# Shared-MLP half-tiles placed inside the stage of output projections and norms, with two PSUM banks left for that stage and the routing spread over fewer half-tiles

## Chip, cores and metric

The kernel runs on one core of one Trainium2 chip. The metric is device time of one execution in microseconds (us); of several executions the median counts. Engines: TensorE (PE; PEld is its weight load), VectorE (DVE), ScalarE (ACT), GpSimd (POOL), and SyncE (SP), which issues most of the transfers.

## What is computed

```python
x = x + xattn(layernorm(x), ctx, ctx, ...)      # 4 x 512 tokens of 256, 16 heads, dilated segments, sigmoid gate
x = x + ffn(layernorm(x), ...)

def ffn(x, gate_w, base_wgu, base_wd, exp_wgu, exp_wd):      # I = 704, 8 experts, top 2
    base_y = swiglu_mlp(xt, base_wgu, base_wd, I)            # the shared MLP, all 2048 tokens
    probs = softmax(xt @ gate_w)
    topw, topi = top_k(probs, 2); topw = topw / sum(topw)
    out = base_y
    for e in range(8):
        out = out + cw[:, e:e+1] * swiglu_mlp(xt, exp_wgu[e], exp_wd[e], I)
```

The kernel gives each expert only the tokens that are routed to it. fp32 products of the MLPs and of the gate's logits are made from a high and a low part of each operand, so that one product takes three matmuls.

## The kernel before

The 2048 tokens are 8 segments of 256 (`NSEG`) and 16 tiles of 128 (`TILES`). The stages follow each other: input norms and q, k, v, g projections; attention in 12 units; then the stage of interest, the shared MLP with the routing inside it, and 39 expert tiles (`JOBS`). Each engine has one instruction stream, written out by hand and executed in order; semaphores tie the streams together. Nothing is planned at run time but the expert of a tile.

**Stage of projections and norms, step s.** TensorE: `out_project(s)` multiplies the attention output of segment s by Wo (three pairs of matmuls, bank `s % 2`), and `transpose_tokens(s)` transposes the normalised rows (bank `2 + s % 2`); out_project runs two segments ahead. VectorE: `residual1(s)` adds to `x_all` and takes the variance; `token_low2(s-2)` makes the low part of the transposed tokens; `norm2(s-1)` normalises. GpSimd: `rsqrt2` and the low part of one piece of expert weights (`split_low`). ScalarE: `tokens2(s)` makes the high part `x2h` from PSUM, and `split_high` the high part of the same piece of weights. The router's logits (`logits_of(q)`, four groups of two segments) start in this stage.

**Shared MLP.** A tile m has two halves k of the 704 inner columns (384 and 320); H = 2m + k counts them, 0 to 31. TensorE in half H: `up` (12 matmuls, banks 2k and 2k+1), `turn(H-1)` (three transposes into bank 5), `between` (routing), `down(H-2)` (8 or 9 matmuls into bank 4). ScalarE: `silu(H)`, `act_high(H-1)`, sometimes `split_high`. VectorE: `gate(H)` (silu times up), `act_low(H-1)`, every other half `residual` (the sum into `y_s`), then a piece of the routing. Half H's down of k = 0 waits for the residual of two tiles ago.

**Routing** hangs on half numbers: logits (the last group at H = 0), their transposes at 1, VectorE's pieces at H = 2 to 12, then 32 `one_hot` rows, `HOTS` = 3 a half from `HOT_H` = 13, each placed by TensorE in the following half (`place_tokens`), `slot_table` at H = 24, the gathers on GpSimd after it, and at H = 30 the transposes of the first expert tile's tokens. The remaining 18 pieces of expert weights are split at the halves in `BASE_H`.

```python
            for s in range(NSEG):
                transpose_tokens(s, s % 2, next_one=s + 2 < NSEG)
                if s >= 3 and s % 2 == 1:
                    logits_of((s - 3) // 2)
```

Of the kernel before, what the change touches and what calls it, by code (L numbers as in the profile page):

```python
# [18 lines left out]
F32 = mybir.dt.float32  # L19
F32R = mybir.dt.float32r  # L20
# [20 lines left out]
E = 8  # L41
# [19 lines left out]
def build(nc, x, ctx_in, Wq, bq, Wk, bk, Wv, bv, Wg, bg, Wo, bo, gate_w, base_wgu, base_wd,  # L61
# [10 lines left out]
    with es:  # L72
# [119 lines left out]
        zone = Zone(front0, front0 + 8192)  # L192
        logits_t = zone.sb("logits_t", [E, T])
        zone = Zone(front0 + 8192, front0 + FRONT)
        sb = zone.sb
        sg = [sb(f"sg{k}", [P, FA]) for k in range(2)]
        act = [sb(f"act{k}", [P, FA]) for k in range(2)]
        act_h = [sb(f"act_h{k}", [P, FA], F32R) for k in range(2)]
        act_l = [sb(f"act_l{k}", [P, FA], F32R) for k in range(2)]
        y_s = [sb(f"y_s{h}", [P, 2, D]) for h in range(2)]  # L200
        ye = [sb(f"ye{r}", [P, D]) for r in range(DEEP)]
        xg = [sb(f"xg{r}", [P, D]) for r in range(DEEP)]
        xjh = [sb(f"xjh{h}", [P, KD, P], F32R) for h in range(2)]
        xjl = [sb(f"xjl{h}", [P, KD, P], F32R) for h in range(2)]
# [120 lines left out]
        LOGIT_BANK = (5, 6, 7, 6)  # L325
# [356 lines left out]
        def _(sc):  # L682
# [93 lines left out]
            def tokens2(s, h):  # L776

                sc.wait_ge(t2_ps, at(t2_ps, s + 1))
                sc.activation(x2h[:, s, :, :], view(bank[2 + h], KD, SEG), ACT.Copy).then_inc(x2h_rdy, 1)

            sc.wait_ge(gated, UNITS)
# [9 lines left out]

            for q in range(GROUPS - 1):
                logits_out(q)
# [42 lines left out]
            def base_mlp(m):  # L836

                silu(m, 0)
                if m:
                    act_high(m - 1, 1)  # L840
                if m == 0:
                    logits_out(GROUPS - 1)
                if m == TILES - 1:
                    token_high(0, 0)
                for c in base_chunks(2 * m):
                    split_high(c, c % 2, c // 2)
                silu(m, 1)
                act_high(m, 0)
                if m == 2:
                    sc.wait_ge(dif_rdy, 1)  # L850
                    sc.activation(wexp[:, 1, :], wexp[:, 0, :], ACT.Exp).then_inc(ex_rdy, 1)
                for c in base_chunks(2 * m + 1):
                    split_high(c, c % 2, c // 2)

            for m in range(TILES):
                base_mlp(m)
# [21 lines left out]
        def _(pe):  # L878
# [144 lines left out]
            def transpose_tokens(s, h, next_one=True):  # L1023

                if next_one:
                    out_project(s + 2, h)
# [14 lines left out]

            pe.wait_ge(gated, UNITS)
            pe.wait_ge(gwl_rdy, 1)
            for h in range(2):
                out_project(h, h)
            for s in range(NSEG):
                transpose_tokens(s, s % 2, next_one=s + 2 < NSEG)
                if s >= 3 and s % 2 == 1:
                    logits_of((s - 3) // 2)

# [50 lines left out]

            def mlp(m, high, low, slot, before, between=lambda k: None, early=lambda k: None):

                for k in range(2):
                    up(m, k, high, low, slot)
                    early(k)
                    if before is not None or k == 1:
                        turn(m - 1 + k, 1 - k)
                    between(k)
                    if before is not None:  # L1110
                        down(m - 1, k, before)
# [17 lines left out]
            def routing(m):  # L1129

                def between(k):
                    H = 2 * m + k
                    if H == 0:
                        pe.wait_ge(lt_ev, 2)
                        logits_of(GROUPS - 1)
                    if H == 1:
# [5 lines left out]
                    if H == 5:  # L1142
# [4 lines left out]
                    if H == 8:  # L1147
# [12 lines left out]
            pe.wait_ge(x1_rdy, at(x1_rdy, NSEG))  # L1160
            pe.wait_ge(x2l_rdy, at(x2l_rdy, NSEG))
            pe.wait_ge(ring_ld, LOADED)
            for m in range(TILES):
                def tokens(t):
                    return lambda kd: t[:, m // 2, kd, (m % 2) * P:(m % 2 + 1) * P]

                mlp(m, tokens(x2h), tokens(x2l), BASE_SLOT, BASE_SLOT if m else None, routing(m))
# [55 lines left out]
        def _(ve):  # L1223
# [166 lines left out]
            def residual1(s, h):  # L1390

                ve.wait_ge(xo_ps, at(xo_ps, s + 1))
                ve.tensor_tensor(seg_rows(s), seg_rows(s), view(bank[h], 2, D), ALU.add).then_inc(x1_rdy, 1)
                ve.wait_ge(x1_rdy, at(x1_rdy, s + 1))
                variance(seg_rows(s), h, var2)
# [7 lines left out]
            def token_low2(s, h):  # L1403
# [4 lines left out]
                ve.tensor_tensor(rows[0], view(bank[2 + h], KD, SEG), rows[1].bitcast(F32),  # L1408
# [3 lines left out]
            for s in range(NSEG + 2):  # L1412
                if s < NSEG:
                    residual1(s, s % 2)
                if s >= 2:
                    token_low2(s - 2, s % 2)
                if 1 <= s <= NSEG:
                    norm2(s - 1, (s - 1) % 2, (s - 1) // 2)


# [178 lines left out]
            pieces = {2: (route_top,), 3: (route_second_logits, lambda: top_max(1, l2[:, :, :])), 4: (route_second,),  # L1599
                      5: (route_weights,), 6: (route_counts,), 7: (lambda: route_scan(0, 1),),  # L1600
                      8: (lambda: route_scan(2, SCANS - 1),), 9: (route_jobs,), 10: (route_job_experts,),
                      11: (route_places, route_slots), 12: (route_rows,)}
            LAST_HOT = HOT_H - 1 - (-TOPK * NT // HOTS)
            for m in range(TILES):
                for k in range(2):
                    H = 2 * m + k
                    if k == 0 and m >= 2:
                        residual(m - 2)
                    mlp(m, k, first=H == 0)
                    for piece in pieces.get(H, ()):  # L1610
                        piece()
                    if H >= HOT_H:
                        one_hots(H)
                    if H == LAST_HOT + 1:
                        slot_table()
                    if H == 2 * TILES - 2:
                        token_low(0, 0)
# [37 lines left out]
```

## Time and profile before

| | us |
|---|---|
| median of 3 runs | 674.41 (674.26 to 675.18) |
| the profiled execution, its own time | 674.83 |
| its span, first to last instruction | 672.8 |
| TensorE busy | 604.2 |
| VectorE busy | 390.5 |
| ScalarE busy | 257.5 |
| GpSimd busy | 252.8 |

The mean granted clock of TensorE is 0.971 of full speed. The profile is of one execution. Busy time of TensorE is modelled from pipelined matmuls; the distance between the starts of two of them is what one costs. Times in the rows count from the first instruction.

### The profile page before, as it was taken

Reading aid. Unit: us, or ns where it says so; the run is one execution under the profiler, and the core shown is the slowest. Engines: PE = TensorE matmul, PEld = TensorE weight load, DVE = VectorE, ACT = ScalarE, POOL = GpSimd, SP = SyncE. Lnnn points to the kernel's source line nnn. Section 1 sums busy time; section 2 is a strip of 40 time slices with the busy share of each in tenths; the row PEclk is TensorE's granted clock in tenths of the full one; section 3 lists DMA queues with packets and bytes.
Section 4 is the critical chain, followed back from the end, with each engine's and each line's share of the span. In section 5 each row is a group of like instructions: output and inputs, shape, how many; then the busy total and the mean of one; then the engine's idle time right before and its main releaser. Section 6 shows DMA issues by size and latency. Waiting matters only on the chain.

```text
span 672.8 us, 14425 instructions
## 1 busy us (share of the span) xinstructions
PE 604.2 (90%) x4445; PEld 535.3 (80%) x4446; DVE 390.5 (58%) x824; ACT 257.5 (38%) x519; POOL 252.8 (38%) x204
## 2 busy tenths in 40 slices
PE   1999699898998567989999999999999999999993
PEld 1889466656666445889999998999999999999993
DVE  7674588889784794689996443333333333333331
ACT  1554163535454125443333333433333333333331
POOL 5465234453524452333232223333343434334321
PEclk9999799999999888999999999999999999999996
DMA  7798955799985652757554263782736484712211
GB/s 231 268 294 260 260 144 143 196 273 276 287 258 191 189 150 88 261 170 233 182 169 173 87 257 79 283 290 46 270 65 227 103 294 109 227 31 39 39 17 22
DMA packets 68777, 120.76 MB, mean 179 GB/s; under 512 B 8225, under 2 KB 43553, under 8 KB 68737
## 3 DMA queue, kind: packets, MB, share of 16 engines
q1 hardware_dynamic: 58464, 108.42, 50.5%
q0 software_dynamic: 7488, 10.23, 8.9%
q10 hardware_dynamic: 2784, 1.59, 0.9%
q8 instruction: 24, 0.39, 0.3%
q14 instruction: 17, 0.13, 0.1%
HBM read 73.80 MB, written 46.40 MB: 179 GB/s over the span
## 4 chain that ended last, share of the span: by engine, by line
PE 66%; DVE 20%; issue 4%; DMA 2%; SPq 2%; ACT 2%; ACTq 1%; POOL 0%; POOLq 0%; DVEq 0%
PE bank L1068 11%; PE bank L1069 9%; PE bank L1070 9%; PE bank L1096 6%; PE bank L1099 5%; PE bank L1080 5%; PE bank L1098 4%; PE bank L905 4%; DVE nmax L1334 3%; DVE rinv L1358 3%; PE bank L972 3%; DVE xn L1261 2%; PE bank L939 2%; DVE mcol L1344 2%; PE bank L963 2%
## 5 line engine op out<-in xcount | busy, mean ns | idle before, releaser
L1566 DVE TENSOR_TENSOR act<-sg,bank 128x384 f32<-128x384 f32 x110 | 57.2, 520 | 173.1 <-PE bank L1070 152.6
L580 POOL TENSOR_TENSOR hl<-raw,hl 128x768 fp32r<-128x768 f32 x42 | 77.1, 1836 | 136.9 <-ACT hl L740 136.9
L663 POOL DMA_INDIRECT out<-ye,toki x39 | 61.8, 1585 | 164.9 <-ACT ye L822 128.5
L801 ACT ACTIVATE sg<-bank 128x384 f32<-128x384 f32 x110 | 51.1, 464 | 170.8 <-PE bank L1070 170.8
L1096 PE MATMUL bank<-ring,act_h 128*128 (+1 forms) x330 | 102.6, 311 | 5.2 <-DVE y_s L1591 3.9
L1068 PE MATMUL bank<-ring,xjh 128*128 x312 | 104.1, 334 | 3.5 <-issue 3.2
L1070 PE MATMUL bank<-ring,xjh 128*128 x312 | 100.7, 323 | 0.0
L1069 PE MATMUL bank<-ring,xjl 128*128 x312 | 100.5, 322 | 0.0
L1099 PE MATMUL bank<-ring,act_l 128*128 (+1 forms) x330 | 91.1, 283 | 0.0
L808 ACT ACTIVATE act_h<-bank 128x384 fp32r<-128x384 f32 x110 | 54.1, 492 | 77.5 <-PE bank L1080 77.5
L1098 PE MATMUL bank<-ring,act_h 128*128 (+1 forms) x275 | 77.8, 283 | 0.0
L1577 DVE TENSOR_TENSOR act_l<-bank,act_h 128x384 fp32r<-128x384 f32 x110 | 61.2, 556 | 26.9 <-ACT act_h L808 26.7
L760 ACT ACTIVATE pT<-bank 128x512 f32<-128x512 f32 x96 | 50.6, 603 | 63.5 <-PE bank L964 63.5
L1334 DVE TENSOR_REDUCE nmax<-bank 128x2 f32<-128x512 f32 x96 | 61.7, 685 | 14.2 <-PE bank L939 12.9
L1096 PEld LDWEIGHTS bank<-ring,act_h 128*128 128x128 f32 x330 | 63.1, 191 | 6.5 <-DVE y_s L1591 4.8
L1068 PEld LDWEIGHTS bank<-ring,xjh 128*128 128x128 f32 x312 | 58.7, 188 | 8.1 <-issue 6.1
L1099 PEld LDWEIGHTS bank<-ring,act_l 128*128 128x128 f32 x330 | 63.1, 191 | 0.0
L1069 PEld LDWEIGHTS bank<-ring,xjl 128*128 128x128 f32 x312 | 58.8, 189 | 0.0
L1070 PEld LDWEIGHTS bank<-ring,xjh 128*128 128x128 f32 x312 | 58.6, 188 | 0.0
L1080 PE MATMUL bank<-ident,act 128*128 128x128 f32 x330 | 54.0, 272 | 0.3 <-DVE act_l L1577 0.3
L1098 PEld LDWEIGHTS bank<-ring,act_h 128*128 128x128 f32 x275 | 52.7, 191 | 0.0
L963 PE MATMUL bank<-q_st,k_st 128*128 128x256 f32 x192 | 49.8, 294 | 1.5 <-DVE mrow L1353 0.5
(179 smaller groups left out, 1180.4 us busy)
## 6 DMA issues: line engine op xcount, KB each, us to landing
split_tab<-hl SPq DMA_DIRECT2D x28, 704.0 KB, 4.0
ring<-split_tab SPq DMA_DIRECT2D x28, 704.0 KB
raw<-L_ffn_exp_wgu SPq DMA_DIRECT2D x32, 352.0 KB, 4.5
q_st<-qk_tab SPq DMA_DIRECT2D x48, 128.0 KB, 4.1
k_st<-qk_tab SPq DMA_DIRECT2D x96, 64.0 KB, 4.1
split_tab<-hl SPq DMA_DIRECT2D x7, 768.0 KB, 4.4
ring<-split_tab SPq DMA_DIRECT2D x7, 768.0 KB
ring<-split_tab SPq DMA_DIRECT2D x7, 640.0 KB
```

The source lines that it names most:

```text
L580: pool.tensor_tensor(hl[r][:, 1, :], raw[r][:, :], hl[r][:, 0, :].bitcast(F32), ALU.subtract).then_inc(lo_rdy, 1)
L663: pool.indirect_dma_start(out[:, :], bass.IndirectOffsetOnAxis(toki[:, t:t + 1], 0), ye[t % DEEP][:, :], None, compute_op=ALU.add).then_in ...
L963: pe.matmul(o, k_st[u % QBUF][:, hp, keys], q_st[u % QBUF][:, hp, :], start=True, stop=False)
L1068: pe.matmul(o, high(kd), wh, start=(kd == 0), stop=False)
L1069: pe.matmul(o, low(kd), wh, start=False, stop=False)
L1070: last = pe.matmul(o, high(kd), wl, start=False, stop=(kd == KD - 1))
L1080: last = pe.transpose(bank[5][:, b * P:(b + 1) * P], act[k][:, b * P:(b + 1) * P], ident[:, :])
L1096: pe.matmul(y, act_h[k][:, f], wh, start=(k == 0 and b == 0), stop=False)
L1098: pe.matmul(y, act_h[k][:, f], wl, start=False, stop=False)
L1099: last = pe.matmul(y, act_l[k][:, f], wh, start=False, stop=tail)
L1334: ve.tensor_reduce(nmax[u % 2][:, qb, 2 * hp:2 * hp + 2], view(bank[6 + qb], 2, SEG), X, ALU.max, negate=True).then_inc(m_rdy, 1)
L1577: ve.tensor_tensor(act_l[k][:, :], bank[5][:, 0:FA], act_h[k][:, :].bitcast(F32), ALU.subtract).then_inc(al_rdy, 1)
```

## The change

Seven half-tiles of the shared MLP (`EARLY` = 7, H = 0 to 6) are issued in steps 3 to 9 of the stage of projections and norms, on TensorE, ScalarE and VectorE. The MLP uses banks 0 to 5, so the stage keeps bank 6 for out_project and bank 7 for the transposes, one each, and out_project runs one segment ahead. All logits move behind the stage, to H = 7 and 8; the routing's pieces move from H = 2..12 to 10..20, the one-hot rows from 13..23 (three a half) to 21..28 (four a half), the slot table to 29. The 18 pieces of weights are split at halves 7 to 28. The on-chip buffers of the MLP are laid over parts of the first zone that are free earlier.

```diff
-        LOGIT_BANK = (5, 6, 7, 6)
+        LOGIT_BANK = (6, 7, 6, 7)
...
-        BASE_H = [(2 * TILES - 6) * n // (CHUNKS - BASE0 - 1) for n in range(CHUNKS - BASE0)]
+        EARLY = NSEG - 1
+        BASE_H = [EARLY + (2 * TILES - 4 - EARLY) * n // (CHUNKS - BASE0 - 1) for n in range(CHUNKS - BASE0)]
...
-        HOT_H, HOTS = 13, 3
+        HOT_H, HOTS = EARLY + 14, 4
...  ScalarE
-            for s in range(NSEG):
-                tokens2(s, s % 2)
-                if s < MID_CHUNKS:
-                    split_high(MID0 + s, s % 2, (MID0 + s) // 2)
...
+            def base_half(H):
+                m, k = divmod(H, 2)
+                silu(m, k)
+                if H:
+                    act_high((H - 1) // 2, 1 - k)
+                if H in (EARLY + 1, EARLY + 2):
+                    for q in range(2):
+                        logits_out(2 * (H - EARLY - 1) + q)
...
+            for s in range(NSEG + 2):
+                if 1 <= s <= NSEG:
+                    tokens2(s - 1, (s - 1) % 2)
+                if 1 <= s <= MID_CHUNKS:
+                    split_high(MID0 + s - 1, (s - 1) % 2, (MID0 + s - 1) // 2)
+                if s >= 3:
+                    base_half(s - 3)
+            for H in range(EARLY, 2 * TILES):
+                base_half(H)
...  TensorE
             def out_project(s, h):
-                pe.wait_ge(x1_rdy, at(x1_rdy, s - 1))
-                xo = view(bank[h], 2, D)
+                pe.wait_ge(x1_rdy, at(x1_rdy, s))
+                xo = view(bank[6], 2, D)
...
-                pe.wait_ge(x2l_rdy, at(x2l_rdy, s - 1))
-                transposes(bank[2 + h], xn[h]).then_inc(t2_ps, 1)
+                pe.wait_ge(x2l_rdy, at(x2l_rdy, s))
+                transposes(bank[7], xn[h]).then_inc(t2_ps, 1)
...
+            out_project(0, 0)
+            for s in range(NSEG + 2):
+                if s + 1 < NSEG:
+                    out_project(s + 1, (s + 1) % 2)
+                if s >= 3:
+                    base_half(s - 3)
+                if 1 <= s <= NSEG:
+                    transpose_tokens(s - 1, (s - 1) % 2)
+            for H in range(EARLY, 2 * TILES):
+                base_half(H)
...  VectorE
-            pieces = {2: (route_top,), 3: (route_second_logits, lambda: top_max(1, l2[:, :, :])), 4: (route_second,),
+            pieces = {EARLY + n: work for n, work in
+                      {3: (route_top,), 4: (route_second_logits, lambda: top_max(1, l2[:, :, :])), 5: (route_second,),
...
+            for s in range(NSEG + 2):
+                if s < NSEG:
+                    residual1(s, s % 2)
+                if s >= 2:
+                    token_low2(s - 2, s % 2)
+                if 1 <= s <= NSEG:
+                    norm2(s - 1, (s - 1) % 2, (s - 1) // 2)
+                if s >= 3:
+                    base_half(s - 3)
+            for H in range(EARLY, 2 * TILES):
+                base_half(H)
```

## Rows read from the trace of the kernel before

**Rows 1.** Windows of busy time; from:to, length, busy (x instructions), granted clock, DMA share, GB/s.
```profile
221.40:233.68 12.28, 7.51 (x28) 5.81 (x28) 8.21 (x24) 1.89 (x3) 7.22 (x12) 0.88 0.55 180
233.68:262.20 28.52, 19.23 (x70) 11.61 (x71) 22.77 (x50) 8.71 (x15) 12.59 (x12) 0.76 0.49 143
262.20:384.10 121.90, 116.83 (x826) 112.38 (x825) 92.45 (x252) 48.66 (x88) 37.35 (x22) 1.00 0.52 176
268.96:310.79 41.83, 37.91 (x267) 36.82 (x266) 32.79 (x89) 18.68 (x33) 13.39 (x9) 1.00 0.66 222
314.08:358.07 43.99, 42.83 (x299) 40.69 (x298) 42.00 (x126) 14.18 (x27) 12.93 (x7) 1.00 0.62 207
364.43:370.97 6.54, 6.54 (x50) 6.50 (x48) 2.70 (x7) 2.65 (x5) 2.33 (x2) 1.00 0.36 145
384.10:660.00 275.90, 271.13 (x1915) 264.12 (x1913) 103.31 (x237) 99.35 (x233) 93.19 (x72) 1.00 0.49 145
234.30:240.70 6.40, 5.19 (x17) 3.80 (x16) 5.61 (x17) 2.55 (x4) 2.51 (x3) 0.52 0.67 177
```

**Rows 2.** Timeline, one step of the stage on VectorE and GpSimd; start, duration, instruction.
```profile
229.37 0.68 DVE L1393 TENSOR_TENSOR x_all<-x_all,bank 128x512 f32<-128x512 f32 x1
...
231.50 0.69 DVE L1408 TENSOR_TENSOR x2l<-bank,x2h 128x512 fp32r<-128x512 f32 x1
231.61 1.67 POOL L563 TENSOR_TENSOR ring<-raw,ring 128x704 fp32r<-128x704 f32 x1 [1.94 <-ACT ring L730]
232.10 1.65 DVE L1261 TENSOR_SCALAR xn<-x_all,mv,rstd 128x256 f32<-128x256 f32 x2
...
233.68 0.67 DVE L1393 TENSOR_TENSOR x_all<-x_all,bank 128x512 f32<-128x512 f32 x1
```

**Rows 3.** Timeline, the same step on TensorE and ScalarE.
```profile
229.50 0.66 PE L886 MATMUL bank<-ident,xn 128*128 128x128 f32 x4 [2.54 <-DVE xn L1261]
...
230.00 0.60 PE L1019 MATMUL bank<-wo_s,attn 128*128 128x256 f32 x2
...
230.26 0.60 ACT L779 ACTIVATE x2h<-bank 128x512 fp32r<-128x512 f32 x1 [8.24 <-PE bank L886]
...
230.75 0.78 ACT L730 ACTIVATE ring<-raw 128x704 fp32r<-128x704 f32 x1
230.87 0.59 PE L1021 MATMUL bank<-wo_s,attn 128*128 128x256 f32 x2
```

**Rows 4.** Timeline of TensorE, turn, down and the next up after an up.
```profile
366.52 0.49 PE L1080 MATMUL bank<-ident,act 128*128 128x128 f32 x3
366.77 0.36 PE L1096 MATMUL bank<-ring,act_h 128*128 128x256 f32 x1
...
367.92 0.31 PE L1068 MATMUL bank<-ring,x2h 128*128 128x320 f32 x1
```

**Rows 5.** Groups by line; count, busy and mean ns of one, idle before and its releaser.
```profile
L1566 DVE TENSOR_TENSOR act<-sg,bank 128x384 f32<-128x384 f32 x110 | 57.2, 520 | 173.1 <-PE bank L1070 152.6
...
L801 ACT ACTIVATE sg<-bank 128x384 f32<-128x384 f32 x110 | 51.1, 464 | 170.8 <-PE bank L1070 170.8
...
L1577 DVE TENSOR_TENSOR act_l<-bank,act_h 128x384 fp32r<-128x384 f32 x110 | 61.2, 556 | 26.9 <-ACT act_h L808 26.7
```

**Rows 6.** Timelines of ScalarE and TensorE at the start of the shared MLP.
```profile
263.03 1.28 ACT L801 ACT_TABLE_LOAD   x1
```
```profile
264.31 0.40 PE L1037 MATMUL bank<-x2h,gw_h 128*8 128x512 f32 x1
...
267.88 1.15 PE L1139 MATMUL bank<-ident,logits_t 8*128 8x8 f32 x16
```

**Rows 7.** One-hot values by line (ns min/median/max), the indices, and landing of the first gathers.
```profile
L1540 DVE TENSOR_SCALAR val<-iota,posf,wts x32: 285/291/1896, 314.5 to 358.1; 128x40 f32<-128x40 f32 x32
```
```profile
363.65 0.18 DVE L1556 CAST toki<-tokf 128x40 int32<-128x40 f32 x1
```
```profile
DMA to landing us min/median/max: 2.7/3.2/3.7
```

More of the change, by code:

```diff
@@ L197, in build @@
         act = [sb(f"act{k}", [P, FA]) for k in range(2)]
+        xjl = [sb(f"xjl{h}", [P, KD, P], F32R) for h in range(2)]
+        zone = Zone(zone.end, zone.end + KD * D * 4 + 2 * D * 4)
+        ye = [zone.sb(f"ye{r}", [P, D]) for r in range(DEEP)]
+        zone = Zone(zone.end, zone.end + UNITS * SEG * 4)
+        sb = zone.sb
         act_h = [sb(f"act_h{k}", [P, FA], F32R) for k in range(2)]
@@ L200, in build @@
         y_s = [sb(f"y_s{h}", [P, 2, D]) for h in range(2)]
-        ye = [sb(f"ye{r}", [P, D]) for r in range(DEEP)]
-        xg = [sb(f"xg{r}", [P, D]) for r in range(DEEP)]
         xjh = [sb(f"xjh{h}", [P, KD, P], F32R) for h in range(2)]
-        xjl = [sb(f"xjl{h}", [P, KD, P], F32R) for h in range(2)]
+        zone = Zone(zone.end, front0 + FRONT)
+        logits_t = zone.sb("logits_t", [E, T])
+        xg = [zone.sb(f"xg{r}", [P, D]) for r in range(DEEP)]
         NT = 2 * NSEG
@@ L778, in tokens2 @@
                 sc.wait_ge(t2_ps, at(t2_ps, s + 1))
-                sc.activation(x2h[:, s, :, :], view(bank[2 + h], KD, SEG), ACT.Copy).then_inc(x2h_rdy, 1)
-            sc.wait_ge(gated, UNITS)
-            for s in range(NSEG):
-                tokens2(s, s % 2)
-                if s < MID_CHUNKS:
-                    split_high(MID0 + s, s % 2, (MID0 + s) // 2)
+                sc.activation(x2h[:, s, :, :], view(bank[7], KD, SEG), ACT.Copy).then_inc(x2h_rdy, 1)
             def logits_out(q):
@@ L790, in logits_out @@
                     .then_inc(lt_ev, 1)
-            for q in range(GROUPS - 1):
-                logits_out(q)
             def silu(m, k):
@@ L834, in mlp @@
                 act_high(m, 0)
[L836 to L843, printed above, removed]
-                    token_high(0, 0)
[L845 to L849, printed above, removed]
+            def base_half(H):
[6 more added lines that the diff above has]
+                        logits_out(2 * (H - EARLY - 1) + q)
+                if H == 2 * TILES - 2:
+                    token_high(0, 0)
+                if H == EARLY + 6:
                     sc.wait_ge(dif_rdy, 1)
                     sc.activation(wexp[:, 1, :], wexp[:, 0, :], ACT.Exp).then_inc(ex_rdy, 1)
-                for c in base_chunks(2 * m + 1):
+                for c in base_chunks(H):
                     split_high(c, c % 2, c // 2)
-            for m in range(TILES):
-                base_mlp(m)
+            sc.wait_ge(gated, UNITS)
+            for s in range(NSEG + 2):
[7 more added lines that the diff above has]
+                base_half(H)
             def expert_tile(t, r):
@@ L1021, in out_project, with transpose_tokens @@
                 pe.matmul(xo[:, 1, :], group1, wo_s[:, 1, :], start=False, stop=True).then_inc(xo_ps, 1)
-            def transpose_tokens(s, h, next_one=True):
-                if next_one:
-                    out_project(s + 2, h)
+            def transpose_tokens(s, h):
                 pe.wait_ge(xn2_rdy, s + 1)
-                pe.wait_ge(x2l_rdy, at(x2l_rdy, s - 1))
-                transposes(bank[2 + h], xn[h]).then_inc(t2_ps, 1)
+                pe.wait_ge(x2l_rdy, at(x2l_rdy, s))
+                transposes(bank[7], xn[h]).then_inc(t2_ps, 1)
             def logits_of(q):
@@ L1040, in logits_of @@
                 last.then_inc(lt_ps, 1)
[L1042 to L1049, printed above, removed]
             ring_row = ring[:, :, :].rearrange("p r f -> p (r f)")
@@ L1100, in down, with half @@
                 last.then_inc(dn_ps, 1)
+            def half(m, k, high, low, slot, before, between=lambda k: None, early=lambda k: None):
+                up(m, k, high, low, slot)
+                early(k)
+                if before is not None or k == 1:
+                    turn(m - 1 + k, 1 - k)
+                between(k)
+                if before is not None:
+                    down(m - 1, k, before)
             def mlp(m, high, low, slot, before, between=lambda k: None, early=lambda k: None):
                 for k in range(2):
[L1105 to L1111, printed above, removed]
+                    half(m, k, high, low, slot, before, between, early)
             def tile_tokens(t, r):
@@ L1132, in between @@
                     H = 2 * m + k
[L1133 to L1136, printed above, removed]
+                    if H == EARLY:
+                        pe.wait_ge(gwl_rdy, 1)
+                    if H in (EARLY, EARLY + 1):
+                        for q in range(2 * (H - EARLY), 2 * (H - EARLY) + 2):
+                            if q >= 2:
+                                pe.wait_ge(lt_ev, q - 1)
+                            logits_of(q)
+                    if H == EARLY + 2:
                         pe.wait_ge(lt_ev, GROUPS)
@@ L1141, in between @@
                         last.then_inc(lg_ps, 1)
-                    if H == 5:
+                    if H == EARLY + 6:
                         pe.wait_ge(m_in, 1)
@@ L1146, in between @@
                         pe.matmul(bank[7][:, P:2 * P], ones[:, :], mem, start=True, stop=True).then_inc(pre_ps, 1)
-                    if H == 8:
+                    if H == EARLY + 9:
                         pe.wait_ge(pre_ev, 1)
@@ L1159, in _, with base_half @@
             BASE_SLOT = place_of(0) * SET
[L1160 to L1163, printed above, removed]
+            def base_half(H):
+                m, k = divmod(H, 2)
                 def tokens(t):
                     return lambda kd: t[:, m // 2, kd, (m % 2) * P:(m % 2 + 1) * P]
-                mlp(m, tokens(x2h), tokens(x2l), BASE_SLOT, BASE_SLOT if m else None, routing(m))
+                pe.wait_ge(x2l_rdy, at(x2l_rdy, m // 2 + 1))
+                half(m, k, tokens(x2h), tokens(x2l), BASE_SLOT, BASE_SLOT if m else None, routing(m))
+            pe.wait_ge(gated, UNITS)
+            pe.wait_ge(ring_ld, LOADED)
+            out_project(0, 0)
[8 more added lines that the diff above has]
+                base_half(H)
             needs = [pe.alloc_register(f"need{h}") for h in range(2)]
@@ L1392, in residual1 @@
                 ve.wait_ge(xo_ps, at(xo_ps, s + 1))
-                ve.tensor_tensor(seg_rows(s), seg_rows(s), view(bank[h], 2, D), ALU.add).then_inc(x1_rdy, 1)
+                ve.tensor_tensor(seg_rows(s), seg_rows(s), view(bank[6], 2, D), ALU.add).then_inc(x1_rdy, 1)
                 ve.wait_ge(x1_rdy, at(x1_rdy, s + 1))
@@ L1407, in token_low2 @@
                 rows = [t[:, ds(s, 1), :, :].rearrange("p u k t -> p (u k) t") for t in (x2l, x2h)]
-                ve.tensor_tensor(rows[0], view(bank[2 + h], KD, SEG), rows[1].bitcast(F32),
+                ve.tensor_tensor(rows[0], view(bank[7], KD, SEG), rows[1].bitcast(F32),
                                  ALU.subtract).then_inc(x2l_rdy, 1)
             ve.wait_ge(xbo_rdy, NSEG)
[L1412 to L1418, printed above, removed]
             SCANS = (NT - 1).bit_length()
@@ L1604, in _ @@
[L1604 to L1617, printed above, removed]
+            pieces = {EARLY + n: work for n, work in
+                      {3: (route_top,), 4: (route_second_logits, lambda: top_max(1, l2[:, :, :])), 5: (route_second,),
+                       6: (route_weights,), 7: (route_counts,), 8: (lambda: route_scan(0, 1),),
+                       9: (lambda: route_scan(2, SCANS - 1),), 10: (route_jobs,), 11: (route_job_experts,),
+                       12: (route_places, route_slots), 13: (route_rows,)}.items()}
@@ new lines, in _, with base_half @@
+            LAST_HOT = HOT_H - 1 - (-TOPK * NT // HOTS)
+            def base_half(H):
+                m, k = divmod(H, 2)
+                if k == 0 and m >= 2:
+                    residual(m - 2)
+                mlp(m, k, first=H == 0)
+                for piece in pieces.get(H, ()):
+                    piece()
+                if H >= HOT_H:
+                    one_hots(H)
+                if H == LAST_HOT + 1:
+                    slot_table()
+                if H == 2 * TILES - 2:
+                    token_low(0, 0)
```

7 lines of the change are left out of this document (1 added, 6 removed).

## The prediction

> **What bounds the kernel now.** I read the page first for the engines' shares, then the windows of busy time by stage, then the timeline of the stage that the change rebuilds, then the timelines of the shared MLP, and last the groups by line for durations that I need as prices.
>
> The windows [rows 1] split the run into regimes. In the stage of projections and norms (221.40 to 262.20) nothing is full: VectorE is busy 22.77 of 28.52 us in its larger part, TensorE 19.23, and TensorE's mean granted clock there is 0.76, which is a mix of the two levels, 2.4 and 1.2 GHz. The shared MLP (262.20 to 384.10, 32 half-tiles in 121.90 us) is close to TensorE's own time, but not at it: a tile free of routing takes 6.54 us, 3.27 us a half, so 32 halves need 104.6. The rest is routing: its own matmuls, and waits for VectorE, which is busy 42.00 of 43.99 us while it makes the one-hot rows. The experts (from 384.10 on) are TensorE alone, 271.13 of 275.90 us. So whatever moves the start of the experts moves the end by the same amount, and the sum below is for that start.
>
> The timeline of the stage [rows 2] shows its beat. VectorE goes from residual1 (229.37) to the next (233.68) in 4.31 us; it carries the step, and 1.65 us of it is a normalise that stood behind GpSimd's 1.67 us split (its two halves wait until GpSimd is through at 233.28). TensorE does its transposes and three pairs of out_project in between [rows 3] and has time over. That free time is what the change wants to use.
>
> **The change, part by part.** Arithmetic removed: none. The work is the same; order and banks change.
>
> *Steps 0 to 2* of the new stage hold no half-tile. residual1 already sets their pace, so they end where they do now, at 233.68. With one bank for out_project instead of two, out_project(s+1) waits for residual1(s), but VectorE only wants it a step later: nothing.
>
> *Steps 3 to 6, half-tiles 0 to 3.* Here I follow the three queues in the order in which they are issued. TensorE: out_project(s+1), half(s-3), transposes(s-1). ScalarE: tokens2(s-1), split_high, silu(s-3), act_high. VectorE: residual1(s), variance, token_low2, norm2, gate(s-3), act_low. ScalarE's silu stands behind tokens2(s-1), which waits for the transposes that TensorE issues after the whole half-tile. VectorE's gate needs that silu; residual1(s+1) stands behind gate and act_low; and out_project(s+2), which is ahead of the next half-tile on TensorE and has one bank, needs residual1(s+1). That closes a ring through three engines, in which nothing overlaps: residual1 0.68 [rows 2], three pairs of out_project 1.30 (two starts 0.87 apart are two pairs) [rows 3], up 2.09 (from 364.43, where the tile's window begins) and turn with down 1.40 [rows 1, 4], transposes 0.66, a handover of 0.10, tokens2 0.49 and split 0.78 [rows 3], silu 0.46, gate 0.52, act_low 0.56 [rows 5]. That is 9.0 us a step at full clock, where the step now is 4.3 and the half-tile 3.3 beside it. The odd halves are 0.44 shorter (a tile is 6.54 = 3.49 + 3.05). Step 3 has no turn, down or act_low (-1.96), its out_project stands behind transposes(1) (+0.1), and it pays the load of the Silu table, 1.28 [rows 6], which now falls in the ring: 8.5. Step 4 has no down yet (about 1.1 of the 1.40): 7.5. Steps 5 and 6: 9.0 and 8.6. Together 33.6, to 267.3.
>
> *Steps 7 to 9, half-tiles 4 to 6.* out_project has ended, so up runs ahead. In step 7 the down waits for the y residual behind VectorE's residual1 and variance (2.13), token_low2 (0.6), norm2 (0.7) and itself (0.4); then down, transposes, tokens2, silu, gate, act_low follow, 4.0: 7.9. Step 8 has the latter alone, 4.0. Step 9 ends with token_low2, a residual and a down, 2.1. Half-tile 7 can start at 281.3 at full clock.
>
> *The clock.* The ring holds about 26 us of TensorE's work from step 3 to 9. Bounds: nothing at 1.00; 26/0.76 - 26 = 8 at the mean of the stage now [rows 1]. The window from 234.30 to 240.70 was granted 0.52, thus nearly all at 1.2 GHz, and what TensorE did up to 233.68 is the same in both kernels, so I expect that fall again: it doubles some 3.3 us of matmuls in step 3. I take 5 in all: 286.3. The Trainium skill (TensorE: Matmul & The Clock Gate, "Part 1: The HAM clock gate") says that activity releases the throttle; by it, the added matmuls would hold the full clock and the sum would be 5 less. The ring leaves TensorE at work for about 5.4 of 9.0 us, no denser than now.
>
> *Half-tiles 7 to 9* carry all four groups of logits. Six matmuls of 512 columns take 1.39 (0.174 us per 384 columns by the twelve of up [rows 4, 6]), four groups 5.6, the sixteen small transposes 1.1 [rows 6]. Today two groups lie in the stage's free time. logits_out now stands behind act_high in the same half, and TensorE waits for it ahead of down: once act_high and one copy (1.3), once act_high and two (1.8). With 3 halves at 3.27: 19.6, to 305.9.
>
> *Half-tiles 10 to 20* hold the routing pieces that 2 to 12 hold now, which took 41.83 [rows 1]. The loads and splits of the remaining 18 pieces of weights are moved from halves 0 to 26 onto 7 to 28, so ten instead of eight splits fall near these halves. Each can hold VectorE for 1.6 (a val row took 1.896 instead of 0.285 [rows 7]); most hides: +1.0, so 42.8, to 348.7.
>
> *Half-tiles 21 to 28* make 32 one-hot rows, four a half. Now first to last takes 43.99, with seven splits [rows 1]: 7 x 1.6 = 11.2 is blocking, 11 halves of gate, act_low and residual at 1.13 are 12.5, and 20.3 is left, 0.635 a row. New: 8 x 1.13 + 20.3 + six splits x 1.6 = 39.0, and 3.3 from half 21 to its first row, as 310.79 to 314.08 now: the last row is at 391.0. TensorE would need 8 x 3.27 + about 6.4, less than that: the fewer steps are paid by VectorE.
>
> *The table of slots, gather, first expert.* Now the indices stand at 363.8 [rows 7], 5.7 after the last row, and the first gather is used at half 30, with 10 us to spare. New, they stand about 2.6 after the last row (no split in between), the first gather lands 3.9 later (0.2 and at most 3.7 [rows 7]): 6.5. TensorE reaches that wait after 4.4 (matmuls of the rows 0.9, down 1.15, up 2.09, turn 0.25), so it waits 2.1. Then a down and an odd half, 4.2. The experts start at 391.0 + 6.5 + 4.2 = 401.7.
>
> SP's and GpSimd's queues keep their order: a half-tile issues nothing on GpSimd, and stores of y come behind the token stores as before. Stores and loads have a step of 9 us where they had 4.3, so nothing is late there. The ends of the experts are untouched.
>
> Sum: 401.7 against 384.1 is +17.6 us. The profiled execution took 674.83, so 692.4; the median of the runs shown is 0.42 lower, so **692.0**. Differences under about 0.2% (1.3 us) can't be told from no change.
>
> **The rivals.**
>
> *Faster: the half-tiles fit in the gaps.* If the ring does not close and the stage is limited by TensorE's total work, it grows by about 7.7 us (22.9 of matmuls into some 15 idle), and the rest loses seven halves at the mean 3.81 and gains 4.2 for logits: 262.2 + 7.7 + 121.9 - 26.7 + 4.2 = 369.3, or 372 where VectorE's chain decides: 662. For it: TensorE's free time. Against: the order of the queues. It decides from the point where half-tile 7 starts before 281.3 + 5 - 17.6 = 268.7, thus where a step with a half takes under 5 us.
>
> *The stage at 5.9 us a step.* If only the silu's place did not matter and VectorE's work (4.3 + 1.3) set the beat, half 7 would start near 271; the routing behind it is unchanged: about 677.
>
> *Ring as said, full clock and half the later costs:* no clock term, and 3 us less for waits at logits and gather: 684.
>
> *Ring, and low clock through it all:* up to 20 us for the 26 of matmuls instead of 5; at half that, and with each split fully on the path, 700.
>
> The Trainium skill (Perfetto Trace Analysis, "Matmuls") says that independent groups should rotate through PSUM banks, so that emptying one overlaps the next. By it the loss sits in the single out_project bank: with two, out_project(s+1) would not wait for residual1(s), and the step would fall toward 6 us. No row of this case shows a half-tile beside it.
>
> **How the numbers follow.** Forecast 0.50 (687 to 697), 684 0.17, 700 0.14, 677 0.10, 662 0.09. The low end takes in the 684 case and stops short of the two lower ones: 680; the high end 701. Faster 0.09, within 0.2% 0.02, slower 0.89.
>
> **What would show it.** In the profile after: residual1's starts 8 to 10 us apart from step 3 to 6; silu right behind the weight split; VectorE idle ahead of gate, released by silu; TensorE idle ahead of out_project, released by residual1; a table load of 1.28 in the stage; low clock near 234 to 241; the first one-hot row near 352 and the last near 391; a wait of about 2 us for the first gather; experts from about 402, and as long as before. I am wrong if residual1's steps are under 6 us, if the routing from half 7 on takes much under 110 us, or if the experts change.

## The result: 2.7% slower, and the profile after

The changed kernel takes 694.35 us in the median (691.73 to 695.39, 4 runs) against 674.79 for the kernel before on the same chip: ratio 1.0273, interval 1.0245 to 1.0301. Forecast was 692.0, range 680 to 701. The profiled execution took 695.10 us, its span is 693.2; before they were 674.83 and 672.8, so 20.3 us lie between the two profiled executions.

From the first part of the page of the changed kernel, busy time of each engine:

```profile
PE 611.2 (88%) x4445; PEld 542.0 (78%) x4446; DVE 383.5 (55%) x824; ACT 256.1 (37%) x519; POOL 253.0 (36%) x204
```

The count of TensorE's matmuls and of VectorE's instructions is what it was; the work is the same. Of the 20.4 us by which the span grew, TensorE is busy 7.0 (611.2 against 604.2, the same matmuls at a lower clock) and idle 13.4. Windows of busy time of the changed kernel, cut close to where the sum of the prediction cut them (columns as in [rows 1]; half-tile 21 starts at 353.76, the first one-hot row at 358.59):

```profile
234.09:289.14 55.05, 39.24 (x197) 35.69 (x198) 25.71 (x68) 14.07 (x27) 12.61 (x12) 0.81 0.24 77
289.14:308.34 19.20, 16.63 (x113) 12.84 (x111) 3.88 (x9) 6.93 (x13) 4.99 (x3) 1.00 0.35 120
308.34:353.50 45.16, 39.21 (x265) 37.80 (x264) 33.02 (x87) 19.73 (x34) 16.61 (x10) 0.96 0.69 228
358.59:395.00 36.41, 34.98 (x242) 32.79 (x240) 36.08 (x118) 11.53 (x22) 11.10 (x6) 1.00 0.49 173
404.76:680.62 275.86, 270.96 (x1916) 264.22 (x1915) 103.49 (x237) 99.37 (x233) 93.48 (x73) 1.00 0.48 145
```

The experts start at 404.8 instead of 384.1 and last exactly as long as before (275.86 against 275.90 in [rows 1]). All of the change is ahead of them. Steps 3 to 9 with half-tiles 0 to 6 take 55.05 us (first line). In that stretch TensorE is busy 39.24 us, VectorE 25.71 and ScalarE 14.07: nobody is full, which is how a ring looks in windows.

The ring itself can be read from the chain of work that ended last. Here is step 6 of the changed kernel, from one residual1 to the next (start, us, engine, tile, line; in order of time):

```profile
263.66 0.60 DVE x_all L1404
...
264.31 0.70 PE bank L1020 x2
265.01 0.64 PE bank L1021 x2
265.65 0.85 PE bank L1022 x2
266.51 0.27 PE bank L1057
...
269.22 0.33 PE bank L1069 x3
...
270.51 0.45 PE bank L887 x4
...
271.48 0.62 ACT ring L734
272.10 0.30 ACT ring L737
272.40 0.34 ACT sg L796
...
273.17 0.21 DVE act L1570
273.39 0.47 DVE act_l L1579
273.85 0.61 DVE x_all L1404
```

residual1 (L1404), out_project (L1020 to 1022), up (L1057), turn (L1069), down (left out), the transposes (L887), tokens2 and the split (L734, L737), silu (L796), gate (L1570), act_low (L1579), and residual1 again: the links named in the prediction, each starting where the last one ends or after a short piece that the chain calls issue. In step 3 the load of the Silu table lies in it as well:

```profile
241.70 1.28 ACT L796 ACT_TABLE_LOAD   x1
```

The waits of TensorE and of VectorE in the changed kernel, the first from half-tile 4 on and the second from step 3 to 9 (instruction <- releaser: us in total, times, longest):

```profile
PE bank L1085 <- DVE y_s L1593: 9.3, 5, 3.1
PE bank L1110 <- DMA xg<-xn_tab,toki: 1.6, 1, 1.6
PE bank L1136 <- ACT logits_t L787: 1.5, 1, 1.5
...
PE bank L1036 <- ACT logits_t L787: 1.0, 1, 1.0
```
```profile
DVE act L1568 <- ACT sg L796: 27.3, 6, 6.1
```

VectorE stands 27.3 us in six waits for silu. And the ring costs more than its own links. Timeline of TensorE and windows of 2 us around step 4 of the changed kernel:

```profile
244.72 1.22 PE L1020 MATMUL bank<-wo_s,attn 128*128 128x256 f32 x2 [4.35 <-DVE x_all L1404]
...
253.80 0.70 PE L1020 MATMUL bank<-wo_s,attn 128*128 128x256 f32 x2 [3.40 <-DVE x_all L1404]
```
```profile
244.00:246.00 2.00, 1.28 (x3) 1.10 (x4) 1.68 (x7) 0.00 (x0) 0.00 (x0) 0.65 0.61 197
246.00:248.00 2.00, 2.00 (x7) 1.65 (x7) 1.45 (x4) 0.00 (x0) 0.69 (x1) 0.50 0.00 0
248.00:250.00 2.00, 2.00 (x16) 1.99 (x16) 0.00 (x0) 0.00 (x0) 0.00 (x0) 0.99 0.35 131
```

TensorE idles for 4.35 us until residual1 releases it, and comes back to 1.2 GHz: its granted clock, 1.00 from 242 to 244, is 0.50 just when it has work again, and full only from about 248 on. The idle time of 3.40 us ahead of 253.80 is followed by the same about 1 us after TensorE has come back (0.50 from 256 to 258).

### The profile page after: what moved, and what is told of

Read it like the earlier page. It is cut to its first block, busy times and chain, and to the rows that moved or that the text cites. A ratio compares the mean times of both kernels' runs of the same rounds, so it can differ in the third digit from the quotient of the medians.

```text
span 693.2 us, 14457 instructions
## 1 busy us (share of the span) xinstructions
PE 611.2 (88%) x4445; PEld 542.0 (78%) x4446; DVE 383.5 (55%) x824; ACT 256.1 (37%) x519; POOL 253.0 (36%) x204
## 4 chain that ended last, share of the span: by engine, by line
PE 66%; DVE 18%; issue 4%; DMA 3%; ACT 3%; SPq 2%; ACTq 1%; POOL 1%; POOLq 0%; DVEq 0%
PE bank L1057 10%; PE bank L1058 9%; PE bank L1059 9%; PE bank L1085 5%; PE bank L1088 5%; PE bank L1069 4%; PE bank L1087 4%; PE bank L906 3%; DVE nmax L1345 3%; DVE rinv L1369 3%; PE bank L973 2%; PE bank L940 2%; DVE mcol L1355 2%; PE bank L887 2%; PE bank L964 2%
## 5 line engine op out<-in xcount | busy, mean ns | idle before, releaser
L796 ACT ACTIVATE sg<-bank 128x384 f32<-128x384 f32 x110 | 51.1, 464 | 170.2 <-PE bank L1059 170.1
L1057 PE MATMUL bank<-ring,xjh 128*128 x312 | 104.1, 334 | 3.1 <-issue 2.9
L1579 DVE TENSOR_TENSOR act_l<-bank,act_h 128x384 fp32r<-128x384 f32 x110 | 61.1, 556 | 26.4 <-ACT act_h L803 26.2
L1057 PEld LDWEIGHTS bank<-ring,xjh 128*128 128x128 f32 x312 | 58.7, 188 | 7.5 <-issue 5.5
L1069 PE MATMUL bank<-ident,act 128*128 128x128 f32 x330 | 54.2, 273 | 1.6 <-DVE act_l L1579 1.3
```

What stands on the lines that cost most here:

```text
L1057: pe.matmul(o, high(kd), wh, start=(kd == 0), stop=False)
L1069: last = pe.transpose(bank[5][:, b * P:(b + 1) * P], act[k][:, b * P:(b + 1) * P], ident[:, :])
L1579: ve.tensor_tensor(act_l[k][:, :], bank[5][:, 0:FA], act_h[k][:, :].bitcast(F32), ALU.subtract).then_inc(al_rdy, 1)
```

## Experiments

Times of experiments stand beside the kernel before on their own chip. Each expectation was written before its run.

**1. The half-tile's ScalarE work ahead of tokens2 and the split.**

```diff
             for s in range(NSEG + 2):
+                if s >= 3:
+                    base_half(s - 3)
                 if 1 <= s <= NSEG:
                     tokens2(s - 1, (s - 1) % 2)
                 if 1 <= s <= MID_CHUNKS:
                     split_high(MID0 + s - 1, (s - 1) % 2, (MID0 + s - 1) // 2)
-                if s >= 3:
-                    base_half(s - 3)
```

> The changed kernel with one edit on ScalarE: in each step of the stage its half-tile work (silu, act_high) is issued ahead of tokens2 and split_high, so the silu no longer stands behind the transposes that TensorE issues after the half-tile. Theory (the ring through ScalarE's order): gate and act_low can run while TensorE is at its turn, down and transposes; a step of 3 to 6 goes from 9.9 us (mean of residual1's starts from 234.09 to 273.77 in the changed kernel) to about 5.8, half-tile 7 starts near 272 instead of 289, and the total is about 678 (673 to 683). Rival (the single out_project bank is the loss, the silu's place is not): at most 3 us better, 691 or more. Rival (all of the loss sits in the routing that came later): unchanged, about 694.

Measured: 676.88 us, ratio 1.0024 (1.0002 to 1.0046); expected 678. residual1 in this kernel, and its windows from step 3 to half-tile 7:

```profile
246.17 0.68 DVE L1404 TENSOR_TENSOR x_all<-x_all,bank 128x512 f32<-128x512 f32 x1
...
251.92 0.68 DVE L1404 TENSOR_TENSOR x_all<-x_all,bank 128x512 f32<-128x512 f32 x1
```
```profile
235.80:270.67 34.87, 30.65 (x197) 28.23 (x198) 28.97 (x68) 15.19 (x27) 12.86 (x12) 1.00 0.41 124
```

Steps of 5.5 us in the mean (235.80 to 257.85 are four) instead of 9.9, the clock at 1.00 instead of 0.81, half-tile 7 at 270.7 instead of 289.1. No arithmetic, bank or wait count differs from the changed kernel; one place in one queue was worth 17.5 us by the medians and 16.8 by the ratios to the kernel before, with the low clock that went with the ring. Both rivals fall. A shorter ring is left: in step 5 the chain of waits goes from residual1 (246.25) through out_project (to 248.47), up (to 250.55), turn, act_high and act_low to the next residual1 (252.00), 5.75 us. VectorE itself is busy 19.87 of the 22.05 us of the four steps, so little more can be had there.

**2. Only the split out of the ring.**

```diff
                     tokens2(s - 1, (s - 1) % 2)
-                if 1 <= s <= MID_CHUNKS:
-                    split_high(MID0 + s - 1, (s - 1) % 2, (MID0 + s - 1) // 2)
                 if s >= 3:
                     base_half(s - 3)
+                if 1 <= s <= MID_CHUNKS:
+                    split_high(MID0 + s - 1, (s - 1) % 2, (MID0 + s - 1) // 2)
```

> The changed kernel with one edit on ScalarE: split_high of the weights is issued last in each step, after silu and act_high, instead of between tokens2 and silu. Theory (every term between the transposes and residual1 is in the ring): the 0.78 us of the split leave four steps, 3.1 us, total about 691 (690 to 692.5). Rival (the steps are set by something else, such as VectorE's own work or TensorE's): no change, 694.

Measured: 692.95 us, ratio 1.0252 (1.0205 to 1.0299), above its range of 690 to 692.5. In total time it can't be told from the changed kernel (1.0273, 1.0218 to 1.0327 beside experiment 8). In the stage it can: residual1 goes from 235.66 to 270.87 in four steps, 35.2 us, against 38.2 (235.46 to 273.65) in the changed kernel's second profile, 3.0 where 3.1 was expected. Behind that the clock takes the lead back: 0.66 against 0.83 from 272 to 282, and then two ten-microsecond windows at 0.83 and 0.85 (312 to 322, 342 to 352), where the changed kernel's second profile has one at 0.83 (302 to 312). Of the lead 0.5 us is left where the first expert's tokens arrive (397.71 against 398.21). So the term is in the ring; the total is inconclusive.

**3. out_project behind the half-tile on TensorE.**

```diff
-                if s + 1 < NSEG:
-                    out_project(s + 1, (s + 1) % 2)
                 if s >= 3:
                     base_half(s - 3)
+                if s + 1 < NSEG:
+                    out_project(s + 1, (s + 1) % 2)
```

> The changed kernel with one edit on TensorE: out_project(s+1) is issued after the half-tile of its step, ahead of the transposes, so that up no longer stands behind residual1 and its single bank. Theory: up runs ahead, and the step is then set by transposes, tokens2, split, silu, gate, act_low and after them VectorE's residual1, variance, token_low2 and norm2, which the next transposes wait for: about 7.1 us instead of 9.0 at full clock, 8 us in all, total about 686 (683 to 689). Rival (rotation of banks is all that is missing): the step falls to 6 us, total 682 or less. Rival (this link does not bind): 694.

Measured: 684.59 us, ratio 1.0140 (1.0088 to 1.0192); expected 686. residual1 in this kernel:

```profile
250.63 0.68 DVE L1404 TENSOR_TENSOR x_all<-x_all,bank 128x512 f32<-128x512 f32 x1
...
257.52 0.68 DVE L1404 TENSOR_TENSOR x_all<-x_all,bank 128x512 f32<-128x512 f32 x1
```

6.9 us a step from step 4 to 6, expected 7.1 (step 3, with the table load, takes 8.7, so the four make 29.4): a different, shorter ring (transposes, ScalarE, gate, act_low, then residual1 to norm2 and the next transposes). Bank and PSUM use are unchanged here too, so this link can be taken out by order alone. What a second bank would have done was not tried.

**4. The kernel before, with only its routing moved.**

```diff
-        HOT_H, HOTS = 13, 3
+        HOT_H, HOTS = 21, 4
...
-            pieces = {2: (route_top,), ...
+            pieces = {8 + n: work for n, work in
+                      {2: (route_top,), ...
```

(TensorE's two routing matmuls and ScalarE's exp move by the same eight halves.)

> The kernel BEFORE the change with only its routing moved, without any half-tile in the stage: the routing's pieces at half-tiles 10 to 20 instead of 2 to 12, one-hot rows four a half at 21 to 28, slot table at 29. Theory (lateness and density of the routing cost little by themselves; the loss comes from a stage that gives nothing back for seven half-tiles, and from logits and waits put on the path): about 676.5 (675 to 679), with a wait of 1 to 2 us for the first gather. Rival (the late, denser routing is the main loss): 684 or more.

Measured: 675.64 us, ratio 1.0007 (0.9975 to 1.0039). Lateness and density of the one-hot rows alone cost nothing that the total can show, within its interval of -1.7 to 2.6 us (logits and weight splits stay where they were). In the profile the 32 half-tiles take 1.3 us more (123.28 against 122.0 in the kernel before, from the first up to the first expert's), with a wait of 1.2 us for the first gather; this kernel's half-tiles happen to start 1.0 sooner:

```profile
261.21:384.49 123.28, 116.24 (x828) 111.97 (x826) 86.58 (x252) 48.79 (x88) 37.24 (x22) 1.00 0.52 174
```

**5. Edits 1 and 3 together.**

> The changed kernel with both edits that opened the ring: on ScalarE the half-tile's silu and act_high ahead of tokens2 and split_high, and on TensorE out_project(s+1) behind the half-tile. Theory: with either edit the ring is already open and VectorE's own work (about 5.2 us a step) is next, so the second edit adds little: steps of about 5.3 instead of 5.5, total 1 to 2 us under the silu-first kernel, about 675. Rival (the two links add up): 8 us under it, 669 or less.

Measured: 674.23 us, ratio 0.9979 (0.9956 to 1.0002), 0.45% under experiment 1 in ratio, a little more than expected in time but within the interval of it; the two profiled spans are equal (673.3 and 673.1). The gains of the two edits don't add up: VectorE is busy 19.46 of the 20.90 us of steps 3 to 6, and the chain of waits there runs through VectorE alone.

**6. and 7. The logits into the stage, then the routing one half-tile earlier.** Both have edits 1 and 3. In 6:

```diff
-        LOGIT_BANK = (6, 7, 6, 7)
+        LOGIT_BANK = (6, 6, 7, 6)
...  TensorE, between turn and down
+                    if H == EARLY - 3:
+                        pe.wait_ge(gwl_rdy, 1)
+                        pe.wait_ge(x1_rdy, at(x1_rdy, NSEG))
+                        logits_of(0)
+                    if H == EARLY - 1:
+                        pe.wait_ge(lt_ev, 1)
+                        logits_of(1)
                     if H == EARLY:
-                        ... logits_of(0), logits_of(1)
+                        pe.wait_ge(x2l_rdy, at(x2l_rdy, NSEG))
+                        logits_of(2)
+                        pe.wait_ge(lt_ev, 2)
+                        logits_of(3)
...  ScalarE: copies of groups 0 and 1 after act_high in halves 5 and 7, of 2 and 3 ahead of act_high in half 8
```

and in 7 the pieces, the one-hot rows (20 to 27), the slot table (28) and the last split (27) are one half earlier.

> The kernel with both edits, and logits moved: group 0 is issued in half-tile 4, group 1 in half-tile 6 (in bank 6, which out_project has left), groups 2 and 3 in half-tile 7, the transposes of logits in half-tile 8; their copies are issued ahead of act_high. All later routing stays where it is. Theory (what the early half-tiles gain is lost again on the path behind the stage, part of it in logits and in waits for them): the waits of 1.0 and 1.5 us for the copies go, and 1.4 to 2.8 us of the logits' matmuls fall into TensorE's wait for the y residual: 3 to 4 us under the kernel with both edits, about 671. Rival (VectorE's chain of routing decides, and it isn't moved): no more than 1 us.

> As the kernel with logits in the stage, with all later routing one half-tile earlier: pieces at 9 to 19, one-hot rows at 20 to 27, slot table at 28, the last split at 27. Theory: the wait of 1.5 us for the first gather goes; the pieces now sit in the other half of each tile, so the waits of TensorE for the y residual (7.7 us in the silu-first kernel, behind pieces in odd halves) change too, to either side by up to 2 us: 668 to 672. Rival (nothing of the routing's place matters, as when it alone was moved later in the kernel before): equal to the kernel with logits in the stage within 1 us.

Measured: 667.82 us, ratio 0.9880 (0.9856 to 0.9904), and 664.12 us, ratio 0.9827 (0.9799 to 0.9856). Six steps 6.4 us under the kernel of experiment 5 where 3 to 4 were expected; seven, 3.7 under six, lies below its range of 668 to 672. TensorE's waits in experiment 6, from step 3 to the experts:

```profile
PE bank L1087 <- DVE y_s L1600: 5.1, 4, 2.1
...
PE bank L1112 <- DMA xg<-xn_tab,toki: 1.5, 1, 1.5
...
PE bank L1143 <- ACT logits_t L787: 0.2, 1, 0.2
```

The waits for copies of logits fall from 2.5 (1.5 and 1.0) in experiment 5 to 0.2, those for the y residual, in which logits are now hidden, from 7.7 to 5.1. In 7 the gather's wait (1.5) is gone, and the y residual's is 5.7. Windows of experiments 5, 6 and 7 from step 3 to the experts:

```profile
234.04:384.59 150.55, 135.54 (x897) 125.95 (x898) 109.03 (x302) 56.85 (x103) 50.21 (x34) 0.97 0.51 170
```
```profile
234.55:378.06 143.51, 133.69 (x896) 124.53 (x897) 108.01 (x302) 56.62 (x103) 50.16 (x34) 0.98 0.53 178
```
```profile
234.28:373.30 139.02, 130.46 (x896) 121.39 (x897) 110.96 (x302) 56.82 (x103) 50.25 (x34) 1.00 0.55 184
```

From 5 to 6 the stretch loses 7.0 us: 5.2 of TensorE's idle time (15.0 to 9.8) and 1.9 of its busy time, for matmuls that are the same. From 6 to 7 it loses 4.5: 1.3 of idle time and 3.2 of busy time. So most of what these two profiles say for 7 over 6 is clock, part of it in step 3 (0.50 from 236 to 238 in 6, 1.00 in 7), where both kernels do the same. Low clock behind the stage went from two ten-microsecond windows at 0.83 (300 to 310 and 320 to 330) with experiment 5 to 0.85 and 0.98 (320 to 340) and to none, which I had priced at nothing. Experiment 7 beats both kernels, the one before by 1.7% (interval 1.4 to 2.0).

**8. The logits alone, in the changed kernel, and the changed kernel again.** The edit of experiment 6 without 1 and 3.

> The changed kernel with only the logits moved (group 0 in half-tile 4, group 1 in 6, groups 2 and 3 in 7, transposes in 8, copies ahead of act_high); the ring of the stage stays closed. Moving them in the kernel with both edits gave 6.4 us, twice what their waits and hidden matmuls explain; that kernel also lost spells of low TensorE clock behind the stage. Theory (the gain is waits 2.5, hidden matmuls 1.4 or more, and low-clock spells that follow TensorE's waits in the routing): 4 to 7 us under the changed kernel, 687 to 690. Rival (the gain hung on the open ring): under 3 us, 691 or more.

> The changed kernel itself, unedited, beside the others on the same chip: 692 to 696, with residual1's starts about 9.9 us apart in steps 3 to 6. If low clock in the stage is due to what the ring leaves of TensorE's activity, the mean granted clock of the stage from step 3 on is again near 0.8; if it was a chance of the first profile, it is clearly different.

Measured: 684.36 us, ratio 1.0124 (1.0069 to 1.0180), against 693.44, ratio 1.0273 (1.0218 to 1.0327), for the changed kernel again. 9.1 us, more than the 4 to 7 expected. From the profiles, whose spans lie 9.2 apart: 1.1 stands ahead of step 3 (234.40 against 235.46), where the two kernels are the same. From there to the experts it is 159.01 against 167.15 us, with TensorE idle 21.8 against 27.1, 5.3 less, and busy 137.2 against 140.1, 2.9 less with a clock of 0.96 against 0.95. Of the idle time 5.1 are waits (10.3 against 15.4 behind the last residual1). The repeated profile has residual1 at 235.46, 245.55, 254.66, 263.60 and 273.65: 9.5 a step, with a clock of 0.83 in both ten-microsecond windows from 262 on (0.83 and 0.67 in the first profile). So low clock comes again with the same kernel, but not in every step: from 252 to 262 the second profile is at 1.00, behind an idle stretch of 3.41 us ahead of 255.39. Nor does it need this ring, since the stage of the kernel before stood at 0.76 [rows 1].

## Why the prediction held, and where it didn't

*Steps 0 to 2:* step 3 begins at 234.09, said 233.68, but the agreement is luck. The prediction put the single bank of out_project at nothing here. residual1 of step 1 in the kernel before and in the changed kernel:

```profile
226.58 0.68 DVE L1393 TENSOR_TENSOR x_all<-x_all,bank 128x512 f32<-128x512 f32 x1
```
```profile
226.99 0.69 DVE L1404 TENSOR_TENSOR x_all<-x_all,bank 128x512 f32<-128x512 f32 x1 [1.51 <-PE bank L1022]
```

In the changed kernel residual1 waits 1.51 us for an out_project that itself waited for the residual1 before it, at 1.2 GHz, and comes 3.71 us after it, where it came 2.10 after it. From the first out_project to step 3 it takes 13.6 us against 12.3. The attention ahead of it, which is the same, ended 1.0 us sooner in this profile and hid that. So in this place the single bank, with out_project one segment ahead instead of two, does cost 1.4 us. It is less where the clock is full: in the second profile of the changed kernel, at 1.00 from 228 on, the two residual1 are 2.34 apart and the stretch takes 12.5.

*The ring, 33.6 us at full clock for steps 3 to 6:* measured 39.7 with the low clock in it (9.90, 9.08, 10.51, 10.19). What the clock has of it can be read from the same 130 matmuls in experiment 3, which has them at 1.00 (first line; the second is the changed kernel):

```profile
235.10:264.52 29.42, 22.18 (x130) 18.81 (x130) 16.71 (x46) 10.53 (x19) 11.20 (x10) 1.00 0.36 109
```
```profile
234.09:273.77 39.68, 27.64 (x130) 24.82 (x130) 17.05 (x46) 10.52 (x19) 11.19 (x10) 0.83 0.26 81
```

TensorE is busy 5.5 us longer, which leaves 34.2 for the ring at full clock. Its order, its members, the table load inside it and the wait of VectorE for silu are in the rows above; experiments 1, 2 and 3 change one place each and shorten the four steps by 17.6, 3.0 and 10.3 us (the second against the changed kernel's second profile), where 16.4, 3.1 and 8 were expected. In the first and the third some 5.5 of that is the low clock, which went too. This is the part on which the sign hung.

*The clock, taken at 5 of 0 to 8:* too small. Over steps 3 to 9 the changed kernel keeps TensorE busy 39.24 us, experiment 1 at 1.00 only 30.65 for the same 197 matmuls: 8.6 us, just over the bound, and 6.8 in the second profile (37.41). The prediction had counted 26 us of matmuls where there are 30.65. Half-tile 7 starts at 289.14, said 286.3, only 2.8 late, because steps 7 to 9 at full clock were priced too high: 14.0, while 15.4 less the other 3.1 of the clock leaves 12.3. The Trainium skill (TensorE: Matmul & The Clock Gate, "Part 1: The HAM clock gate") says that activity releases the throttle. As a forecast of full clock for this stage that failed: TensorE had more matmuls, but also longer idle stretches between them (up to 4.35 us, before up to 2.54 in the step of [rows 3]). Its mean clock in the stage went from 0.76 to 0.81, over a stretch about twice as long. The 684 rival, which had full clock, fails on that. My guess that the fall from 234.30 to 240.70 would come again at 0.52 was only half right: 0.73 there, and further falls in the later steps.

*Half-tiles 7 to 9, 19.6:* 19.20, with the two waits at 1.0 and 1.5 for 1.3 and 1.8.

*Half-tiles 10 to 20, 42.8:* missed, 45.4 (308.34 to 353.76), 3.6 more than half-tiles 2 to 12 took before, where 1.0 was allowed. TensorE waits 5.9 us for the y residual here, 3.9 there, and a spell of low clock (0.72 in 318 to 324) follows the first of these waits; I priced the clock in the stage only.

*One-hot rows, 39.0 and 3.3 ahead of them:* 36.4 and 4.8. The sum that added every blocking in full was too high; a second spell of low clock (0.76 in 351 to 358), behind the third wait for the y residual, delays the first row. "The fewer steps are paid by VectorE" was right for these halves (busy 36.08 of 36.41 us), and small as a cost: experiment 4 has them with 1.3 us more in its profile and no loss in total.

*Gather and first expert, 10.7:* 9.8, with a wait of 1.6 for 2.1. The experts start 3.1 us later than said: stage with clock and half-tiles 10 to 20 cost some 5 more, and the other terms some 2 less. So the path and the sign were right for the reasons given, and part of the closeness of 692.0 to 694.35 comes from misses that cancel.

*The rivals.* 662, half-tiles in the gaps, is refuted for this kernel, but its condition (a step under 5 us, half-tile 7 before 268.7) was close: experiments 1 and 5, with steps of 5.5 and 5.2 and half-tile 7 at 270.7 and 269.2, are level with the kernel before. 677, the stage at 5.9, is what opening the ring gives: 676.9. From the rule on rotating through PSUM banks (Trainium skill, Perfetto Trace Analysis, "Matmuls") the prediction had drawn a step of about 6 us with a second bank. No run gave out_project a second bank; experiments 1 and 3 reach 5.5 and 6.9 with one. The link it names is real, since out_project waits up to 4.35 us for residual1, and order takes it out too; whether a second bank would do as well stays open.

**Where the early half-tiles' gain went** has an answer that the prediction had only in parts. With the edit of experiment 1, half-tile 7 starts 17.2 us sooner than before (270.7 against 287.85 us in the timeline of the kernel before), and the experts start no sooner (384.3 against 384.1): the last 25 half-tiles take 113.6 instead of 96.3. Of these 17.4 us, 6.7 are the logits and their transposes (4 x 1.39 + 1.1), 2.5 their waits, 3.2 more wait for the y residual (5.6 in three against 2.4 in three), 1.5 the gather, 0.5 the routing's other matmuls; about 3 are left for the one-hot rows and the clock. Experiments 6 and 7 win back 10 of them.

## What to carry to other kernels

When work is interleaved with a stage, write down each engine's queue for one step and look for a cycle: a consumer that is issued behind something which waits for the end of the new work makes the step the sum of its links, whatever the busy shares say. In windows a ring shows as a long stretch in which no engine is full, and in the chain of waits as the same lines in turn; the cure here was a place in a queue, with no more banks and no faster operation. Then follow what the moved work had covered: here the logits and routing behind it took the whole gain back until they were moved as well.

## What the runs showed of the hardware

TensorE's granted clock fell to 0.50 after single idle stretches of 4.35 and 3.40 us although it had been at 1.00 up to them, and the fall hit the matmuls that followed. But the length of a wait does not tell whether the clock falls. In the second profile of the changed kernel it stayed at 1.00 behind 3.41 us. And of two waits of the same length and place, in experiment 1 (first line) and experiment 5, the first left the clock at 1.00 and behind the second it was 0.50 from 260 to 262:

```profile
262.16 0.39 PE L1085 MATMUL bank<-ring,act_h 128*128 128x256 f32 x1 [2.06 <-DVE y_s L1593]
```
```profile
259.13 0.58 PE L1085 MATMUL bank<-ring,act_h 128*128 128x256 f32 x1 [2.04 <-DVE y_s L1593]
```

Over steps 3 to 9 the clock was 0.81 and 0.87 in the two profiles of the changed kernel, 1.00 in experiment 1 and 0.95 in experiment 5. So the shorter ring went with less low clock in each case, and one or two profiles of each kernel can't say how much of that is chance.
